# The fold of the routed experts' norm bias as one wide product per expert, and the order of the expert loads

**Profile.** One profiled execution on the slowest core, in us unless ns is written; L12 is line 12 of the kernel. 1 busy time (PEld: TensorE's weight loads), 2 busy tenths in 40 slices (PEclk: granted clock), 3 DMA queues, 4 the chain that ended last, 5 costly groups with the idle time before them and its releaser, 6 DMA issues.

```text
span 1056.7 us, 24777 instructions
## 1 busy us (share of the span) xinstructions
PE 932.9 (88%) x7911; PEld 660.0 (62%) x7911; DVE 725.7 (69%) x2128; ACT 656.1 (62%) x1433; POOL 513.6 (49%) x808
## 2 busy tenths in 40 slices
PE   2699999999999999978998889985887899999992
PEld 0244444444444445457787777764776899999992
DVE  6789998888898889443678888888642233343544
ACT  2178888888888888844588777863433344444440
POOL 5566665556666661000005555555576355555552
PEclk9889999999999999987899998996899899999996
DMA  7322223222222322033012222213245444466865
GB/s 206 89 63 64 67 64 104 67 69 69 64 64 65 104 70 59 3 103 128 32 51 78 77 69 77 80 39 109 97 142 146 146 154 158 161 217 203 276 208 180
DMA packets 91243, 111.50 MB, mean 106 GB/s; under 512 B 13524, under 2 KB 68426, under 8 KB 91120
## 3 DMA queue, kind: packets, MB, share of 16 engines
q1 hardware_dynamic: 82048, 92.61, 29.1%
q0 software_dynamic: 8640, 16.93, 4.9%
q10 hardware_dynamic: 432, 0.39, 0.2%
HBM read 29.65 MB, written 23.09 MB: 50 GB/s over the span
## 4 chain that ended last, share of the span: by engine, by line
PE 29%; DVE 17%; issue 3%; DMA 3%; SPq 3%; ACT 1%; POOL 0%; DVEq 0%; POOLq 0%; ACTq 0%
PE mix_bpt L1931 11%; PE mix_bph L1921 6%; PE mix_bpvg L1921 5%; DVE mix_stat L1376 3%; DVE mix_ST L1431 2%; PE mix_bpt L1913 1%; PE mix_bpvg L1807 1%; PE mix_bpo L1788 1%; DVE X L1448 1%; PE mix_bph L1775 1%; DMA L<-attn_WX 1%; PE mix_bpvg L1808 1%; DVE mix_MM L1444 1%; SPq L1042 1%; DVE X L1437 1%
## 5 line engine op out<-in xcount | busy, mean ns | idle before, releaser
L599 DVE TENSOR_REDUCE attn_NM<-attn_smax 128x2 f32<-128x512 f32 x512 | 325.6, 683 | 45.8 <-PE attn_smax L729 43.6
L524 ACT ACTIVATE attn_PR<-attn_score 128x512 f32<-128x512 f32 x512 | 278.3, 599 | 58.9 <-PE attn_score L745 56.1
L1171 POOL DMA_INDIRECT sorted_rows<-mix_ZX,mix_SI x128 | 126.4, 988 | 178.8 <-issue 126.6
L1179 POOL DMA_INDIRECT results<-mix_YS,mix_IT x142 | 141.1, 994 | 129.8 <-DVE mix_IT L1678 85.4
L729 PE MATMUL attn_smax<-attn_KP,attn_QP 64*128 64x256 bf16 x1024 | 170.9, 279 | 16.6 <-DMA attn_KP<-attn_edge 14.0
L745 PE MATMUL attn_score<-attn_QP,attn_KP 64*128 64x256 bf16 x1024 | 165.4, 273 | 11.6 <-DVE attn_NM L599 8.8
L1309 ACT ACTIVATE mix_W<-mix_bph,L 128x256 f32<-128x256 f32 x142 | 60.4, 473 | 162.0 <-PE mix_bph L1921 162.0
L745 PEld LDWEIGHTS attn_score<-attn_QP,attn_KP 64*128 64x128 bf16 x1024 | 70.8, 94 | 115.0 <-ACT attn_PR L524 81.3
L1931 PEld LDWEIGHTS mix_bpt<-attn_W2T,mix_W 128*128 128x128 f32 x1136 | 137.7, 192 | 5.2 <-issue 1.7
L1931 PE MATMUL mix_bpt<-attn_W2T,mix_W 128*128 x1136 | 138.6, 275 | 1.3 <-DVE mix_YB L1685 0.7
L1685 DVE TENSOR_TENSOR mix_YB<-mix_bpt,L 128x256 f32<-128x256 f32 x71 | 30.1, 424 | 159.3 <-PE mix_bpt L1931 156.7
(11 more groups left out here) (316 smaller groups left out, 1590.7 us busy)
## 6 DMA issues: line engine op xcount, KB each, us to landing
L<-attn_WX SPq DMA_DIRECT2D x71, 322.0 KB, 2.8
attn_QP<-attn_S SPq DMA_DIRECT2D x96, 128.0 KB
attn_KP<-attn_S SPq DMA_DIRECT2D x93, 128.0 KB
W2raw<-sorted_rows SPq DMA_DIRECT2D x71, 130.0 KB, 2.1
mix_W<-L SPq DMA_DIRECT2D x32, 257.0 KB
attn_w_raw<-results SPq DMA_DIRECT2D x14, 512.0 KB, 4.9
attn_w_raw<-in_L_ffn_w SPq DMA_DIRECT2D x16, 256.0 KB, 6.1
out<-X SPq DMA_DIRECT2D x7, 512.0 KB, 4.3
```

Of the source, the lines that this page charges most:

```text
L524: nc.scalar.activation(PR[:, n % PRB, :], SC[n % SCB][:, :], ACT.Exp).then_inc(exp_out, 1)
L599: nc.vector.tensor_reduce(NM[:, k % NMB, :, h ^ 1], PM[n % SCB][:, :].rearrange("p (t m) -> p t m", t=TPB), AX.X, ALU.max, negate=True).th ...
L1171: nc.gpsimd.indirect_dma_start(out=sorted_rows, out_offset=bass.IndirectOffsetOnAxis(ap=SI[:, g % ZBUFS, n, i:i + 1], axis=0), in_=ZX[:, g ...
L1179: nc.gpsimd.indirect_dma_start(out=results, out_offset=bass.IndirectOffsetOnAxis(ap=IT[:, j % OUTS, n:n + 1], axis=0), in_=YS[:, j % OUTS, ...
```

**Old kernel.**

| | us |
|---|---|
| median of 3 runs | 1058.73 (1057.13 to 1060.04) |
| profiled execution | 1058.46 |
| its span | 1056.7 |
| TensorE busy | 932.9 (88%) |
| VectorE busy | 725.7 (69%) |
| ScalarE busy | 656.1 (62%) |
| GpSimd busy | 513.6 (49%) |

**Reference program.**

```python
def expert(ls, lb, W1, B1, W2, B2):
    h = jax.nn.gelu(_ln(xf, ls, lb) @ W1.T + B1, approximate=False)   # W1: 512 x 128
    return h @ W2.T + B2
ys = jax.vmap(expert)(expert_ln_scale, expert_ln_bias, w1, b1, w2, b2)   # 8 experts
out = jnp.einsum('te,etd->td', gates, ys)      # the two best experts of a token
```

**Modification.** For each expert the four products of one moving column (`W1T` block stationary, bias column moving) become one: the stationary operand is an 8-column matrix that holds the expert's bias in its own column and zeros elsewhere, and the 512 columns of `W1T` move. The eight products add up in one PSUM bank, a row for each expert. VectorE adds the raw bias rows to them in step 2, and TensorE turns the sum in step 3, where VectorE copies it to `B1`; the turn of the raw bias rows in step 0 is gone. SyncE issues `b2o` after the loads of three experts and `sel` after those of six.

```diff
+    BIAS_STEP = (ER + FOLD - 1) // FOLD
...
-        lcol = sb("lcol", [P, 2, ER])
+        lcol, lbias = sb("lcol", [P, ER]), sb("lbias", [P, ER, ER])
...
 # SyncE
-            for e in range(ER):
+            def raw(e):
                 sp.dma_start(routed.w1[:, e, :, :], ...).then_inc(routed.expert_in[e], 16)
                 sp.dma_start(routed.w2[:, e, :], t["L1_ffn_w2"][e]).then_inc(routed.expert_in[e], 16)
+            for e in range(3):
+                raw(e)
             sp.wait_ge(b2_set, 2)
             sp.dma_start(b2o_rows, b2o[:, :]).then_inc(b2_out, 16)
+            for e in range(3, 6):
+                raw(e)
             sp.wait_ge(chosen, 1)
             sp.dma_start(sel[:, :], index[:, 0:1]).then_inc(sel_in, 16)
+            for e in range(6, ER):
+                raw(e)
             sp.wait_ge(sel_in, 16)
...
 # GpSimd
+            nc.gpsimd.memset(lbias[:, :, :], 0.0).then_inc(consts, 1)
...
 # VectorE, fold(e)
                 if e == 0:
                     dve.wait_ge(l_full, 1)
-                    nc.vector.tensor_copy(lcol[:, :, :], PM[:, COLS:COLS + 2 * ER]...).then_inc(l_out, 1)
-                    nc.vector.tensor_copy(B1[:, :, :].rearrange("p e n -> p n e"), PM[
-                        :, COLS + 2 * ER:COLS + (2 + HBLOCKS) * ER]...).then_inc(l_out, 1)
+                    nc.vector.tensor_copy(lcol[:, :], PM[:, COLS:COLS + ER]).then_inc(l_out, 1)
+                    nc.vector.tensor_copy(lbias[:, :, :].rearrange("p a b -> p (a b)")[:, 0::ER + 1],
+                                          PM[:, COLS + ER:COLS + 2 * ER]).then_inc(l_out, 1)
...
                 if e == ER - 1:
-                    nc.vector.tensor_tensor(B1[:, :, :], B1[:, :, :], PM[:, 256:256 + ER * HBLOCKS]..., ALU.add)\
-                        .then_inc(bias_out, 1)
+                    dve.wait_ge(routed.rows_in, 64)
+                    nc.vector.tensor_tensor(routed.bias_rows[:, :], PT1[0:ER, :], routed.bias_rows[:, :], ALU.add)\
+                        .then_inc(l_out, 1)
+            def fold_bias():                       # step 3, after norm_stats(0, 3)
+                dve.wait_ge(l_full, 2)
+                nc.vector.tensor_copy(B1[:, :, :].rearrange("p e n -> p n e"),
+                                      PM[:, COLS:COLS + HBLOCKS * ER]...).then_inc(bias_out, 1)
...
 # TensorE, fold(e)
-                    for n in range(HBLOCKS):
-                        mm = nc.tensor.transpose(PM[:, COLS + (2 + n) * ER:COLS + (3 + n) * ER],
-                                                 routed.bias_rows[:, n * P:(n + 1) * P], ident[0:ER, 0:ER])
...
-                for n in range(HBLOCKS):
-                    at = 256 + e * HBLOCKS + n
-                    mm = nc.tensor.matmul(PM[:, at:at + 1], W1T[:, e, tile_cols(n)], lcol[:, 1, e:e + 1], start=True, stop=True)
-                mm.then_inc(bias_full, 1)
+                nc.tensor.matmul(PT1[0:ER, :], lbias[:, e, :], W1T[:, e, :], start=(e == 0), stop=(e == ER - 1))\
+                    .then_inc(bias_full, 1)
+            def fold_bias():                       # step 3, between the turns of HN and of YN
+                pe.wait_ge(l_out, 3)
+                for n in range(HBLOCKS):
+                    mm = nc.tensor.transpose(PM[:, COLS + n * ER:COLS + (n + 1) * ER], routed.bias_rows[:, tile_cols(n)],
+                                             ident[0:ER, 0:ER])
+                mm.then_inc(l_full, 1)
```

More of the change, by code:

```diff
@@ L1152, in _ @@
             nc.gpsimd.memset(half_[:, :], 0.5).then_inc(consts, 1)
-            pool.wait_ge(consts, 16)
+            nc.gpsimd.memset(lbias[:, :, :], 0.0).then_inc(consts, 1)
+            pool.wait_ge(consts, 17)
             nc.gpsimd.affine_select(out=tri[:, :], in_=tri[:, :], compare_op=ALU.is_gt, fill=0.0, base=0,
@@ L1266, in shares @@
                         .then_inc(shared, 1)
-            act.wait_ge(consts, 18)
+            act.wait_ge(consts, 19)
             for k in range(STEPS):
@@ L1343, in _ @@
             nc.vector.tensor_scalar(rwS[:, :], PT1[:, 2 * C:2 * C + ER], rls[:, 0:1], None, ALU.mult).then_inc(mix_set, 1)
-            dve.wait_ge(consts, 18)
+            dve.wait_ge(consts, 19)
             nc.vector.tensor_copy(rev[:, :], revi[:, :]).then_inc(mix_set, 1)
@@ L1602, in fold @@
                     dve.wait_ge(l_full, 1)
-                    nc.vector.tensor_copy(lcol[:, :, :], PM[:, COLS:COLS + 2 * ER].rearrange("p (n e) -> p n e", n=2))\
+                    nc.vector.tensor_copy(lcol[:, :], PM[:, COLS:COLS + ER]).then_inc(l_out, 1)
+                    nc.vector.tensor_copy(lbias[:, :, :].rearrange("p a b -> p (a b)")[:, 0::ER + 1], PM[:, COLS + ER:COLS + 2 * ER])\
                         .then_inc(l_out, 1)
-                    nc.vector.tensor_copy(B1[:, :, :].rearrange("p e n -> p n e"), PM[
-                        :, COLS + 2 * ER:COLS + (2 + HBLOCKS) * ER].rearrange("p (n e) -> p n e", n=HBLOCKS)).then_inc(l_out, 1)
                 dve.wait_ge(a_full, e + 1)
@@ L1612, in fold @@
                     dve.wait_ge(a_out, done + 1)
-                    nc.vector.tensor_scalar(W1T[:, done, :], W1T[:, done, :], lcol[:, 0, done:done + 1], None, ALU.mult)\
+                    nc.vector.tensor_scalar(W1T[:, done, :], W1T[:, done, :], lcol[:, done:done + 1], None, ALU.mult)\
                         .then_inc(a_scaled, 1)
                 if e == ER - 1:
-                    nc.vector.tensor_tensor(B1[:, :, :], B1[:, :, :], PM[:, 256:256 + ER * HBLOCKS].rearrange("p (e n) -> p e n", e=ER),
-                                            ALU.add).then_inc(bias_out, 1)
+                    dve.wait_ge(routed.rows_in, 64)
+                    nc.vector.tensor_tensor(routed.bias_rows[:, :], PT1[0:ER, :], routed.bias_rows[:, :], ALU.add).then_inc(l_out, 1)
+            def fold_bias():
+                dve.wait_ge(l_full, 2)
+                nc.vector.tensor_copy(B1[:, :, :].rearrange("p e n -> p n e"), PM[:, COLS:COLS + HBLOCKS * ER].rearrange(
+                    "p (n e) -> p n e", n=HBLOCKS)).then_inc(bias_out, 1)
             norm_stats(0, 0)
@@ L1635, in _ @@
                     norm_stats(0, k)
+                if k == BIAS_STEP:
+                    fold_bias()
                 if valid(k - 2):
@@ L1836, in fold @@
                     for n in range(2):
-                        nc.tensor.transpose(PM[:, COLS + n * ER:COLS + (n + 1) * ER], routed.norm_rows[:, n, :],
-                                            ident[0:ER, 0:ER])
-                    for n in range(HBLOCKS):
-                        mm = nc.tensor.transpose(PM[:, COLS + (2 + n) * ER:COLS + (3 + n) * ER],
-                                                 routed.bias_rows[:, n * P:(n + 1) * P], ident[0:ER, 0:ER])
+                        mm = nc.tensor.transpose(PM[:, COLS + n * ER:COLS + (n + 1) * ER], routed.norm_rows[:, n, :],
+                                                 ident[0:ER, 0:ER])
                     mm.then_inc(l_full, 1)
```

**After the run.** The kernel needs nearly the same time, 0.43% less.

| | before | after |
|---|---|---|
| median | 1058.73 us (13 runs, 1056.40 to 1063.25) | 1053.85 us (13 runs, 1050.83 to 1056.91) |
| ratio after to before | | 0.9957, 95% interval 0.9943 to 0.9971 |
| profiled execution | 1058.46 us, span 1056.7 us | 1053.71 us, span 1052.0 us |
| start of the stage (issue of `L`'s load) | 463.44 us | 462.98 us |
| first product of step 1, from there | 26.4 us | 23.9 us |

The kernel is 4.9 us faster in the median. The attention stage before it, which the change does not touch, ends anywhere from 463.0 to 465.5 us in the profiled executions of this study, so marks are counted from the start of the stage. A fold is the work on one routed expert's weights, and a turn is a transpose by TensorE. The gain is made in the first 57 us and is held to the routed experts' stage.

A forecast was written before the change was run, and what follows sets the result against it. Until 545 us SyncE's issues and TensorE were taken to bound the kernel, later VectorE. Loads -1.5, bias products -1.0, step 3 +1.0 and clock -1.4 sum to -2.9 us, so 1055.8 us, range 1051.5 to 1059.5.

The forecast's parts named there:

- The order of the loads: Ahead of step 1's first product: selected weights there 3 to 4 us sooner, but only 1.5 us gained, folds limiting next.
- The bias products: In the five folds outside the first step: one 512-column product replaces four one-column products, 0.2 us less each, 1 us.
- The clock: TensorE after the folds, at 507 us: 512 streaming columns may keep the clock up, 2.3 us at chance 0.6, so 1.4.
- The wait in step 3: TensorE waits for VectorE's 8x512 add, 0.67 us instead of 0.2, then turns four blocks, 0.4 us: about 1 us lost.
- That what is gained early is carried to the end: Whole kernel: gains before 545 us start VectorE's later chain sooner and should reach the end nearly whole.

**Why the prediction was nearly right, and where its steps failed.**

The prediction was 1055.8 us, 2.9 us faster, and the time was 1053.85, 4.9 us faster; in a second set of runs it was 2.6 us faster. The direction and the range held. Of the four terms of the sum, one held (step 3), the saving on the bias products was not there, and the loads and the clock were put too low. That the range held is in part luck: the 1.0 us that the bias products did not save made up for a part of what the loads and the clock gave beyond the sum. That the 2.6 us lie near the 2.9 is luck too. In what follows, a fold is the work on one routed expert's weights, a turn is a transpose by TensorE, and the first product of a step is the one that needs the selected weights.

**The main cause.** Two limits stood side by side ahead of the first product of step 1, and the change moved both: the selected weights came sooner by the order of the issues, and the folds ended sooner because TensorE's clock stayed at its higher level. Each half alone gave nothing in the median or less: with only the order of SyncE's loads changed the kernel took 1059.22 and 1059.91 us against 1058.28 and 1058.03 (1058.1 and 1058.3 without the eight of 24 executions at 1070 to 1072 us), with only the wide products 1057.95 against 1058.28, ratio 0.9997 (0.9986 to 1.0008). Together they gave 4.9 and 2.6 us. Counted from the start of the stage, the first product of step 1 stood at 26.4 us before, at 25.6 with the order alone, at 26.6 with the wide products alone, and at 23.9 with both. The first scan of the recurrence came 0.5 us sooner with the order alone, 2.0 with the wide products alone, and 5.9 and 6.5 with both.

**The order of the loads, said to give 1.5 us "the folds being the next limit".** The limit was right for the kernel as it was, and the size too high: with the order alone it was 0.8 us, and 0.6 in a second profile, as 0.67 us of the 1.62 us that TensorE had waited for the weights hid a wait for ScalarE's copy of the turned tiles. With the whole change it was 2.5 us, because the folds were no longer that limit: TensorE waited for the weights again, for 1.75 us, and they were there 2.5 us sooner and not the 3 to 4 that the prediction said. From the first turn of `w1` to the turn behind the folds it was 9.3 us before (477.91 to 487.19) and 7.2 after (477.32 to 484.51). The step that failed: the prediction took its two effects as separate terms and gave the clock nothing in step 0.

**The bias products, said to save 0.2 us in each of five folds.** This step failed. A product of 512 columns took 1.02 us, as long as the four one-column products with 1.05, and the fold took 2.39 us instead of 2.33. The 0.86 us were worked out from a row of the chain, where two passes of 256 columns show 0.43 us from one start to the next; the 1.05 us was a whole record with its tail. From one start to the next the two are 0.95 us for the wide product and 0.92 us for the four narrow ones. The term is nil, or 0.3 us the other way over five folds, and not -1.0.

**The clock, given 1.4 us.** The mechanism was right and the size too small. The clock was at the lower level in 481 to 493 and in 505 to 511 us before, and in neither after. The first product of step 1 went from 3.75 to 1.97 us and that of step 2 from 3.78 to 1.99, 1.8 us each, and the last one-column product and the turn ahead of step 2's product had run slow too: from product to product step 1 was 17.3 us before and 14.8 after, 2.5 less. The prediction had looked only at the second fall, and priced that one well: from the last bias product of step 1 until the products next behind step 2's first were through, it was 7.5 us before (504.05 to 511.56) and 5.1 after (499.46 to 504.60), 2.4 us less, against the 2.3 of the prediction. The first fall, left out though its 3.75 us lay in the same trace, was worth 1.7 us by the same measure from the product of step 1 on (489.89 to 494.37, against 486.92 to 489.66). Together that is 4.1 us on TensorE's path, against the 1.4 of the sum, which were the 2.3 at a chance of 0.6. That the wide product does it was shown by putting one beside the one-column products, with the new order of the loads kept: the clock was 1.00 throughout, and 7.6 us of added work cost 0.3 us at the first scan.

**The wait in step 3, said to cost 1.0 us.** It was there, 0.58 us for VectorE's add and 0.41 for the turns. From the turn ahead of the first product to that product was 1.3 us before (519.83 to 521.14) and 2.1 after (512.97 to 515.04), so 0.8 us net: this term held.

**That what is gained early is carried to the end.** In the profile it was, up to the routed experts' stage: 5.9 us at the first scan and 6.3 us there. At the end of the span 4.3 us were left in the first profile and 6.5 in the second (586.8 against 593.3 us). The last stage took 313.2 us before, and 315.3 and 313.3 in two executions of the changed kernel; over the eight profiled executions of all kernels, none of which changes that stage's program, it took 311.8 to 315.3 us, so it varies by about as much as the difference sought. The medians, 4.9 and 2.6 us, are both less than the trace's 6.3; one profile of each cannot say why.

Open remain: why the clock fell where it did (with the new product over 128 of the 512 columns, and the norm's bias so left out of three of four blocks, it stayed up in the folds and fell only for the product of step 1, and the kernel took 1051.39 us); why with the order alone 8 of 24 executions took 1070 to 1072 us, when none of the changed kernel did in 23; and where the 2.0 us that the wide products alone had gained at the first scan went: 1.5 of them were still there at the last but one pair of scans of the recurrence, 252 us into the stage, and 0.4 at the routed experts' stage, 28 us later.

**What to carry to other kernels.**

Where an engine waits for the later of two things, price a change to both together: here the early weights alone and the fast folds alone gave nothing, and both gave 2.6 and 4.9 us. A wait can hide another: what is gained by shortening it ends at the next thing that the engine needs. Look at the granted clock of every stretch around the change and at how long one and the same product takes in it: a product that took 3.75 and 3.78 us beside 1.99 was worth more than any instruction that was saved. And compare costs in one measure only, start to start or whole records.

**What the runs showed of the hardware.**

TensorE's clock fell to 0.50 after folds that kept it busy for 5.96 of 7 us with turns and one-column products, and stood at 1.00 when a product with 512 moving columns was added to the same folds. Behind folds with the 512-column product it fell to 0.50 after a wait of 4.55 us for the weights, and not after waits of 1.75 and 0.95 us; behind folds with a product of 128 columns it fell after a wait of 1.27 us, and the product behind it took 3.34 us. Four 128x1 products, each with its load of 128 columns, take about as long as one 128x512 product with a load of 8 columns: 0.92 and 0.95 us start to start. VectorE's add of 8x512 from PSUM took 0.67 us, as long as that of 128x512.
